# Another order of PE, VectorE and ScalarE work in a two-layer cross-interaction kernel

## The diff under test

PE's loop order becomes A, B, turn, groups, C, squares. VectorE makes both split products, then both remainders, then the whole product. ScalarE rounds both split products ahead of the transposed chunk and the four copies to `p`. In the tail the third w1 piece is rounded and subtracted two late parts later, and ScalarE rounds late parts 4 and 5 ahead of the last four copies to `p`. No operation is added or taken away.

```diff
@@ scalar
             for c in range(2, CHUNKS):
                 x1_to_sbuf(c - 1)
+                if c + 1 < CHUNKS:
+                    high(c + 1, 0)
+                    high(c + 1, 1)
+                turned_to_sbuf(c - 1)
                 if c == 2:
 
                     act.wait_ge(weights_low, 4)
                     act.wait_ge(step_done[1], WHOLE_PAIRS)
-                p_to_sbuf(c - 2, 0)
-                p_to_sbuf(c - 2, 1)
-                if c + 1 < CHUNKS:
-                    high(c + 1, 0)
-                p_to_sbuf(c - 2, 2)
-                p_to_sbuf(c - 2, 3)
-                turned_to_sbuf(c - 1)
-                if c + 1 < CHUNKS:
-                    high(c + 1, 1)
-                else:
-                    late_w1_to_high(1)
+                for g in range(GROUPS):
+                    p_to_sbuf(c - 2, g)
                 if c + 2 == CHUNKS:
                     late_w1_to_high(0)
+                elif c + 1 == CHUNKS:
+                    late_w1_to_high(1)
                 if c % PER_PIECE == 2 and c // PER_PIECE + 1 < PIECES:
                     square(c // PER_PIECE + 1)
             late_p_to_high(0)
@@
             for g in range(GROUPS):
                 p_to_sbuf(CHUNKS - 2, g)
             turned_to_sbuf(CHUNKS - 1)
-            late_w1_to_high(2)
             late_p_to_high(2)
             late_p_to_high(3)
+            late_w1_to_high(2)
+            late_p_to_high(4)
+            late_p_to_high(5)
             for g in range(GROUPS):
                 p_to_sbuf(CHUNKS - 1, g)
-            for part in range(4, LATE_PARTS):
+            for part in range(6, LATE_PARTS):
@@ vector
             for c in range(2, CHUNKS):
                 if c + 1 < CHUNKS:
                     product(c + 1, 0)
+                    product(c + 1, 1)
+                    low(c + 1, 0)
+                    low(c + 1, 1)
                     product(c + 1, 2)
-                    low(c + 1, 0)
-                    product(c + 1, 1)
                 else:
                     late_w1_to_low(0)
                 if c % PER_PIECE == 0 and c // PER_PIECE < PIECES:
                     low_squares(c // PER_PIECE)
-                if c + 1 < CHUNKS:
-                    low(c + 1, 1)
             late_w1_to_low(1)
             late_p_to_low(0)
             late_p_to_low(1)
+            late_p_to_low(2)
+            late_p_to_low(3)
             late_w1_to_low(2)
-            for part in range(2, LATE_PARTS):
+            for part in range(4, LATE_PARTS):
                 late_p_to_low(part)
@@ tensor
             for c in range(2, CHUNKS):
                 pairs(c, 0)
-                if c < WHOLE_PAIRS:
-                    pairs(c, 1)
+                pairs(c, 1)
+                turn_x1(c - 1)
                 groups(c - 2, 0)
                 groups(c - 2, 2)
-                if c >= WHOLE_PAIRS:
-                    pairs(c, 1)
-                turn_x1(c - 1)
                 pairs(c, 2)
                 squares(c)
```

## What the kernel has to compute

```python
x = x_emb                                   # 512 x 39 x 16
for W in (W0, W1):                          # 128 x (39*39), 128 x (128*39)
    inter = (x[:, :, None, :] * x_emb[:, None, :, :]).reshape(B, last * F, D)
    x = jnp.einsum('bid,hi->bhd', inter, W)
    outs.append(x.sum(axis=-1))
return jnp.concatenate(outs, axis=-1)       # 512 x 256
```

## The kernel as it stood

| what | value |
|---|---|
| profiled execution, its own time | 156.87 us |
| its span in the trace | 154.7 us |
| granted PE clock | 1.0 of full speed |
| PE busy | 144.5 us (93%) |
| VectorE (DVE) busy | 119.5 us (77%) |
| ScalarE (ACT) busy | 96.4 us (62%) |
| `z` product on DVE (L454), 31 times | mean 1220 ns |
| `z_whole` product on DVE (L454), 16 times | mean 1218 ns |
| `z_low` on DVE (L459), 26 times | mean 1226 ns |
| `z_high` on ACT (L331), 26 times | mean 1059 ns |
| copy to `p` on ACT (L349), 64 times | 23.9 us in all |
| late part rounded on ACT (L383), 18 times | mean 1099 ns |
| late part's remainder on DVE (L497), 18 times | mean 1221 ns |

### Its profile

How to read it: one execution, slowest core, us unless ns; L and a number is a source line. 1 busy time by engine, 2 the same in 40 slices (tenths; PEclk the granted TensorE clock), 3 DMA queues, 4 the chain that set the end, 5 groups by cost and what they waited for, 6 DMA issues and landing times.

```text
span 154.7 us, 2226 instructions
## 1 busy us (share of the span) xinstructions
PE 144.5 (93%) x816; PEld 102.3 (66%) x816; DVE 119.5 (77%) x109; ACT 96.4 (62%) x161; POOL 27.5 (18%) x53
## 2 busy tenths in 40 slices
PE   6789999999999999999999999999999979999993
PEld 3234445666676766666666766666666869999992
DVE  3487795798978889797988879897964879998600
ACT  3113516685566966667666669665599999975300
POOL 8000071313031303304031230213000000000000
PEclk9999999999999999999999999999999999999999
DMA  4999999696676968684965878234000001000101
GB/s 152 357 359 326 380 295 347 168 364 191 239 212 210 285 185 328 142 316 121 349 221 178 292 178 317 74 89 119 0 0 0 0 4 70 0 4 0 34 0 34
DMA packets 9994, 26.85 MB, mean 174 GB/s; under 512 B 2732, under 2 KB 5804, under 8 KB 8192
## 3 DMA queue, kind: packets, MB, share of 16 engines
q1 hardware_dynamic: 7568, 22.31, 43.5%
q0 software_dynamic: 2416, 4.41, 9.1%
HBM read 23.09 MB, written 0.52 MB: 153 GB/s over the span
## 4 chain that ended last, share of the span: by engine, by line
DVE 42%; PE 27%; ACT 15%; issue 10%; DMA 4%; SPq 1%; ACTq 0%
DVE z L454 19%; DVE z_low L459 11%; ACT z_high L331 10%; DVE z_whole L454 9%; PE x_acc L553 8%; DMA x_in<-x_rows 4%; PE x_acc L622 3%; PE x_acc L621 3%; PE x_acc L620 3%; PE out_acc L620 2%; PE out_acc L622 2%; PE out_acc L621 2%; ACT late L372 2%; ACT late L383 1%; ACT p L349 1%
## 5 line engine op out<-in xcount | busy, mean ns | idle before, releaser
L331 ACT ACTIVATE z_high<-z 128x1024 fp32r<-128x1024 f32 x26 | 27.5, 1059 | 26.8 <-DVE z L454 26.8
L459 DVE TENSOR_TENSOR z_low<-z,z_high 128x1024 fp32r<-128x1024 f32 x26 | 31.9, 1226 | 14.1 <-ACT z_high L331 14.1
L454 DVE TENSOR_TENSOR z<-x_in 128x1024 f32<-128x1024 f32 x31 | 37.8, 1220 | 4.6 <-DMA x_in<-x_rows 3.1
L553 PE MATMUL x_acc<-z_whole,w_whole 128*128 128x512 f32 x64 | 30.1, 593 | 0.0
L349 ACT ACTIVATE p<-p_acc 128x320 f32<-128x320 f32 x64 | 23.9, 435 | 4.0 <-PE p_acc L599 3.7
L299 POOL DMA_DIRECT2D s_tile<-sq_high x28 | 14.2, 514 | 67.4 <-PE x_acc L575 36.9
L559 PE MATMUL x_acc<-z_high,w_high 128*128 128x512 f32 x52 | 21.9, 420 | 3.8 <-DVE z_low L459 3.7
L599 PEld LDWEIGHTS p_acc<-blocks,x1t 64*128 64x128 f32 x256 | 17.9, 187 | 6.1 <-issue 6.0
L497 DVE TENSOR_TENSOR p_low<-p,late 128x1024 fp32r<-128x1024 f32 x18 | 21.0, 1221 | 1.0 <-ACT late L383 0.9
L599 PE MATMUL p_acc<-blocks,x1t 64*128 64x160 f32 x256 | 21.7, 309 | 0.0
L560 PE MATMUL x_acc<-z_low,w_high 128*128 128x512 f32 x52 | 20.5, 394 | 0.0
(11 more groups left out here) (54 smaller groups left out, 184.8 us busy)
## 6 DMA issues: line engine op xcount, KB each, us to landing
x_in<-x_rows SPq DMA_DIRECT2D x14, 1024.0 KB, 5.4
w_in<-w SPq DMA_DIRECT2D x13, 192.0 KB, 6.2
s_tile<-sq_high POOLq DMA_DIRECT2D x28, 72.0 KB, 4.0
x_in<-x_rows SPq DMA_DIRECT2D x2, 768.0 KB, 5.5
blocks<-x_groups SPq DMA_DIRECT2D x64, 20.0 KB, 3.9
x_sq<-x_squares POOLq DMA_DIRECT2D x5, 256.0 KB, 5.9
s_tile<-sq_low POOLq DMA_DIRECT2D x14, 72.0 KB, 5.7
landed<-w SPq DMA_DIRECT2D x2, 256.0 KB, 6.1
```

The costliest lines, as they stand in the source:

```text
L331: act.activation(z_high[:, tiles, :], z[:, tiles, :], ACT.Copy).then_inc(high_done[s], 1)
L454: dve.tensor_tensor(to, second, first, ALU.mult).then_inc(product_done[s], 1)
L459: dve.tensor_tensor(z_low[:, tiles, :], z[:, tiles, :], z_high[:, tiles, :].bitcast(F32), ALU.subtract).then_inc(low_done[s], 1)
L553: mm = pe.matmul(acc, weights, moving, start=(t == 0), stop=False)
```

## Expected

The prediction took a ring through VectorE and ScalarE, not PE at 93% busy, to bound the loop. 157.0 us less 5.3 us of loop gain plus 0.7 us of tail loss gave 152.4 us, range 150.9 to 154.3 us.

## Timing with the edit

Run time went down by 3.0%.

| | before | after |
|---|---|---|
| median | 156.94 us (156.87 to 157.05, 4 runs) | 152.25 us (151.94 to 152.74, 4 runs) |
| profiled execution | 156.87 us | 151.94 us |
| its span | 154.7 us | 149.9 us |
| PE busy | 144.5 us (93%) | 143.6 us (96%) |
| VectorE busy | 119.5 us (77%) | 120.3 us (80%) |

The ratio is 0.9703, 95% interval 0.9676 to 0.9730. The kernel is faster by 4.7 us with the same 2226 instructions.

The account below looks back on a forecast made before the run.

Parts of the forecast that it names:

- a ring of VectorE and ScalarE: Loop: five VectorE operations of about 1.16 us pitch plus a 1.12 us wait for ScalarE's rounding give 6.97 us a chunk.
- The new period: Loop: PE loses about 0.25 us idle and 0.1 us exposed weight load a chunk, leaving about 6.6 us.
- The loop's gain: Loop: 12 periods give back some 4.6 us, the first and last split chunks together perhaps 0.7 us more.
- VectorE fits: Loop: VectorE needs about 5.8 us a chunk, 6.5 us with a remainder of squares, so PE's list becomes the limit.
- Transfers: Loop: transfers of x keep some 7 us of slack.
- The tail: After the loop: copies to p end later against PE, waits move to other late parts, net loss about 0.7 us.
- the wait at late part 0: Tail: its remainder comes about 1.1 us later against PE, which waits about 0.8 us.
- The 1.0 us wait at late part 4: Tail: PE was expected to wait 1.0 us at this late part.
- The way to a slower kernel: Loop: ScalarE's list becomes the ring, 1.2 us in four chunks, tail 1.5 us worse, about 158.5 us; slower 0.04.
- the ring summed to about 6.9 us: Loop, PE's order put back: B's end, product 1, low 0, A, groups, B and hand-overs, about 6.9 us a chunk.
- its terms gave 8.0 us: Loop, ScalarE's order put back: nine terms from groups through copies, roundings and B to turn, stated as 8.2 us a chunk.
- only one was summed, 6.95 us: Loop, VectorE's order put back: five VectorE operations of 1.16 us pitch plus about 1.1 us rounding wait, 6.95 us a chunk.

## Review

### Why the prediction was right, and where its terms were off

The main cause: before, each chunk took 6.97 us because VectorE made product 1 and then stood 1.12 us for ScalarE's rounding of it (0.52 us where a remainder of squares filled part of the wait), while TensorE waited 0.25 us for the remainder. The change closed those waits and left TensorE's own list, 6.62 us a chunk, as the limit. Thirteen TensorE matmuls (3.0 us) left out gave 0.3 us in the kernel before and 2.9 us in the changed one, which shows that the limit moved.

- **What bounds the loop.** The prediction read a ring of VectorE and ScalarE behind a TensorE that is 93% busy. Right: the share of the chain that ended last went from 42% VectorE and 27% TensorE to 88% TensorE. The Trainium skill (Trainium Kernel Development and Optimization, Best Practices) says not to judge how near TensorE is to its roofline by matmul busy time, but by MFU (the share of peak arithmetic that the kernel does) and the busy share of weight loads. The trace agrees on the first: matmul busy went from 93% to 96% only, while the wait changed sides. The busy share of weight loads moved as little, from 66% to 69%, so here it did not tell the two limits apart either.
- **The new period.** About 6.6 us was forecast, from 6.97 less 0.25 us of wait and 0.1 us of exposed weight load. Measured 6.62 us. The terms inside moved more than that. From start to start, steps A and B (the split products) got 0.24 us shorter, and groups up to their successor 0.32 us, the wait included. But the transposes ahead of groups got 0.09 us longer and step C (the whole products) behind groups 0.11 us.
- **The loop's gain.** Forecast 5.3 us: 4.6 us for twelve periods and 0.7 us for the ends. The 4.6 is more than its own terms give, since twelve times 0.35 us is 4.2 us. Measured 5.06 us where the tail begins: the twelve periods gave 4.28 us and the way to the first of them 0.79 us.
- **VectorE fits.** The forecast was about 5.8 us a chunk, 6.5 with squares. In the changed kernel its list takes 5.9 us, and 6.62 us with squares (69.08 to 75.70 us). There VectorE started its next product with no idle time, and after the other chunks with 0.4 to 1.0 us. With the 13 TensorE matmuls left out the same lists took 5.76 and 6.39 us (49.00 to 54.76 and 55.39 us), as forecast, in a period of 6.40 us. So in a chunk with squares VectorE is close behind TensorE as the next limit.
- **Transfers.** No product in the loop waited for a transfer of x. Right, though the 7 us of slack that it gave were not measured.
- **The tail.** This is the step that missed: a net loss of about 0.7 us was forecast, and 0.26 us measured. The rounding of w1 piece 1 and the remainder of late part 0 came about 1.2 us later against TensorE, as said (1.1 forecast), and so did the wait at late part 0 (0.8 forecast, 0.87 measured). The 1.0 us wait at late part 4 did not come. TensorE took 3.13 us from part 2 to part 4 (122.56 to 125.69 us), against 2.95 us in the kernel before, so that part cost about 0.2 us. Its remainder started at 124.32 us and was done by about 125.5 us, when TensorE came for it. Why the forecast expected it 1.0 us late cannot be read from it. With the old tail behind the new loop the kernel took 153.06 us, so the new tail order is worth about 0.8 us of the 4.7.
- **Luck in the sum.** 152.4 us was forecast and 152.25 us measured. The loop gave 0.2 us less than forecast and the tail lost 0.4 us less, so part of that closeness is two misses that offset each other.
- **The way to a slower kernel.** The prediction named ScalarE's list, with copies and squares ahead of the x1 copy, at 1.2 us every third chunk. It did not close in the changed kernel: in a chunk with squares the x1 copy ended at 49.55 us and the transposes that need it began at 50.34 us. But it is real. With only VectorE's order put back the kernel took 162.05 us, and every third chunk was up to 8.16 us long instead of 7.07 us. The forecast's 158.5 us for this case does not follow from its terms: four times 1.2 us and 1.5 us on top of 157.0 us, with no gain, is 163.3 us.

The three orders of the loop are one change. With TensorE's order alone put back the kernel took 157.35 us, with VectorE's 162.05 us, with ScalarE's 169.06 us (one run), and with none 152.25 us; the kernel before took 156.9 us. Each order closes a different ring, and the changed kernel is faster only with all three. Whether some other pair of orders would be better was not tried.

### What to carry to other kernels

Where several engines run fixed lists with single buffers between them, find the rings in the chain of waits, sum each, and compare it with the longest list of any one engine. Here the largest of them was the period: with TensorE's order put back the ring summed to about 6.9 us and measured 7.06 us, and with ScalarE's its terms gave 8.0 us and it measured 8.00 us. Overlooking a ring cost more: with VectorE's order put back only one was summed, 6.95 us, and a second made every third chunk up to 8.16 us long. A wait for another engine inside a list can be filled by doing the other half's like operation there (both products, then both remainders). Here every list in the ring had to be turned with it, or the wait only moved to another engine. To tell whether an engine that is over 90% busy is the limit, take a little of its work away and see whether the period moves.

### What was not expected of the hardware

- The cost of a step on TensorE depended on what stood ahead of it. The four whole-precision matmuls of step C took 1.31 us to the squares matmul behind transposes and 1.42 us behind groups. The four transposes took 0.44 us up to C, and 0.53 us up to groups. In the changed kernel such changes of kind gave back 0.2 us of what A and B together saved. With TensorE's order put back, C behind transposes took 1.32 us again.
- VectorE operations of 1.22 us follow each other every 1.14 us when they wait for nothing, and 1.21 us where a remainder comes behind a product. With the 13 matmuls left out of the changed kernel, two products took 2.36 us from the start of the first to the end of the second, and so did two remainders. So a list is summed by the times from start to start, not by the lengths.
